# Moving table look-up work, first statistics and three gate/up blocks in a fused four-layer kernel

## The diff under test

In S4D, ScalarE copies the last sums out of PSUM first, then makes 3 leaves, copies the first sequence's rows into h, makes 2 leaves, and copies the second's (before: 3 leaves ahead of the sums, 5 behind them; 2 more are now made in attention). VectorE takes the statistics of the first layernorm at the end of S4D instead of at the start of attention, and GpSimd their inverse root; the 9 parts there go, and attention's first place has 15 instead of 7. Eight instead of 11 gate/up blocks of the first sequence stand within the second scan; block 8 comes right after the last state, block 9 after the transposes of the second sequence's features, block 10 near the end, before the second sequence's last. Features of the second sequence get a place of their own, so they need not wait for the first's blocks. The parts within the second scan go from 16 to 6; "last" has 4 instead of 10, and each of the 12 places behind it 4, where there were 11 of 2. Fillers WARM[0], WARM[8] and WARM[9] (3, 6 and 0) go.

```diff
-SUMS_PARTS = (5, 9)
-FIRST_PARTS = 7
+SUMS_PARTS = (6, 0)
+FIRST_PARTS = 15
...
-           [0, 1, 1, 1, 2, 1, 1, 2, 1, 2, 1, 1, 1, 1, 0, 0])
-LAST_PARTS = 10
-GATE_PARTS = 2
-
-WARM = (3, 10, 3, 0, 6, 2, 3, 10, 6, 0)
+           [0, 0, 0, 1, 0, 1, 0, 1, 0, 1, 0, 1, 0, 1, 0, 0])
+LAST_PARTS = 4
+GATE_PARTS = 4
+
+
+
+SCANNED, SHARED = 8, 10
+GATE_ORDER = [(0, k) for k in range(SHARED)] + [(1, k) for k in range(IB - 1)] + [(0, IB - 1), (1, IB - 1)]
+
+WARM = (0, 10, 3, 0, 6, 2, 3, 10)
...
+            inverse_root(eng, 0, C["mv1_r"], C["ve1"][:, :], C["rs1"][:, :], halves, None, C["rs1_r"])
...
-            lu.scalar_leaves(eng, ("powers", NCH - 1))
             evacuate(NCH - 1)
-            lu.scalar_leaves(eng, "sums")
+            lu.more_leaves(eng, 3)
             for c in range(NB):
                 eng.wait_ge(by_token, c + 1)
                 eng.activation(h[:, c], PS[:, c * T:(c + 1) * T, :], ACT.Copy).then_inc(h_done, 1)
+                if c == 0:
+                    lu.more_leaves(eng, 2)
...
-            lu.vector_parts(eng, "start of attention")
+            eng.wait_ge(h_done, 1)
+            statistics(eng, [h[:, 0, t, :] for t in range(T)], C["st1"], C["mv1"], C["ve1"], C["st1_s"], 0, C["mv1_r"])
...
+            lu.more_leaves(eng, 2)
             transposed_x(0)
...
-            stats_h(0)
             normalise(0)
...
-        fT = xn[:, :, :].rearrange("p t d -> p (t d)").rearrange("p (k s) -> p k s", k=KB)
+
+        fn = [xn, dt[:, 0].rearrange("p k s -> p (k s)").rearrange("p (t d) -> p t d", t=T)]
+        fT = [xn[:, :, :].rearrange("p t d -> p (t d)").rearrange("p (k s) -> p k s", k=KB), zT]
...
-            tanh(NB - 1, 0)
-            for k in range(IB):
-                if k + 1 < IB:
-                    tanh(NB - 1, k + 1)
-                lu.scalar_leaves(eng, ("gate", k))
+            tanh(SCANNED + 1)
+            for g in range(SHARED, NB * IB):
+                tanh(g)
+                if g > SHARED:
+                    lu.scalar_leaves(eng, ("gate", g - 1))
...
+            gated(SCANNED)
             lu.vector_parts(eng, "last")
-            for k in range(IB):
-                gated(last, k)
-                lu.vector_parts(eng, ("gate", k))
+            gated(SCANNED + 1)
+            for g in range(SHARED, NB * IB):
+                gated(g)
+                lu.vector_parts(eng, ("gate", g))
...
-            keep_warm(eng, PS, BB, ident, WARM[8])
+            gate_up(SCANNED)
             features_f(last)
-            keep_warm(eng, PS, GB + 1, ident, WARM[9])
-            for k in range(IB):
-                gate_up(last, k)
+            for g in range(SCANNED + 1, NB * IB):
+                gate_up(g)
```

More of the change, by code:

```diff
@@ L87, in lookup_plan @@
         counts += [(("states", i, n), N_PARTS[i][n]) for n in range(SS)]
-    counts += [("last", LAST_PARTS)] + [(("gate", k), GATE_PARTS) for k in range(IB)] + [("end", 9 * len(LCH))]
+    counts += [("last", LAST_PARTS)] + [(("gate", g), GATE_PARTS) for g in range(SHARED, NB * IB)] + [("end", 9 * len(LCH))]
     by, done = {}, 0
@@ L200, in vector_parts, with more_leaves @@
             self.parts += 1
+    def more_leaves(self, eng, n):
+        for _ in range(n):
+            self.one_leaf(eng, self.leaves_made // 8, LEAF_ORDER[self.leaves_made % 8])
+            self.leaves_made += 1
     def scalar_leaves(self, eng, place):
@@ L617, in attention_phase @@
         slot = sb("slot", [P, TOPK])
[L618 to L621, removed]
         st2 = sb("st2", [P, T, 6])
@@ L654, in attention_phase @@
         c_in, const_s = sem("c_in"), sem("const_s")
-        st1_s, mv1_r, rs1_r = sem("st1_s"), sem("mv1_r"), sem("rs1_r")
+        st1, mv1, ve1, rs1, st1_s, mv1_r, rs1_r = (C[n] for n in ("st1", "mv1", "ve1", "rs1", "st1_s", "mv1_r", "rs1_r"))
         st2_s, mv2_r, rs2_r = sem("st2_s"), sem("mv2_r"), sem("rs2_r")
@@ L709, in router @@
                 eng.tensor_tensor(h[:, i], h[:, i], yn[:, :, :], ALU.add).then_inc(hb_r, 1)
-            root_h(0)
             eng.memset(pt[:, :, :], 0.0).then_inc(pt_zero, 1)
@@ L1092, in _ @@
             wa_in = C["wa_in"]
-            keep_warm(eng, PS, 7, ident, WARM[0])
             eng.wait_ge(xn_r, 1)
@@ L1259, in scan_phase, with gate_place @@
         GATE = 4
-        assert GATE + IB < SS
+        assert GATE + SCANNED < SS
         a = PS[:, GB:GB + 2, :]
[L1265 to L1272, removed]
+        def gate_place(g):
+            shared = g < SHARED
+            banks, tiles, first = ((MB, MB + 1), th, 0) if shared else ((GB, GB + 1, BB, CB), bs, SHARED)
+            at = (g - first) % len(banks)
+            return banks[at], tiles[0:rows_of(GATE_ORDER[g][1]), at, :], max(g + 1 - len(banks), first if shared else 0)
         flat = lambda x: x.rearrange("p k s -> p (k s)")
@@ L1399, in transposed_f, with tanh @@
                 eng.wait_ge(t_f, (b + 1) * T)
[L1400 to L1407, removed]
+                eng.activation(by_tile(fT[b]), by_tile_of(FEATURES[b]), ACT.Copy).then_inc(f_r, 1)
+            def tanh(g):
+                bank, tile, through = gate_place(g)
+                eng.wait_ge(p_gu, g + 1)
                 if through:
                     eng.wait_ge(hh_r, through)
-                eng.activation(gate_tile(b, k), PS[0:m, gate_bank(b, k), 0:SEQ], ACT.Tanh, scale=0.5).then_inc(th_r, 1)
+                eng.activation(tile, PS[0:rows_of(GATE_ORDER[g][1]), bank, 0:SEQ], ACT.Tanh, scale=0.5).then_inc(th_r, 1)
             def step(i, p, front, back):
@@ L1421, in step @@
                         transposed_f(i - 1)
-                    if back and GATE <= n < GATE + IB:
-                        tanh(i - 1, n - GATE)
+                    if back and GATE <= n < GATE + SCANNED:
+                        tanh(n - GATE)
                     if front and n == 8:
@@ L1444, in _ @@
             run(step)
+            tanh(SCANNED)
             transposed_f(NB - 1)
             lu.scalar_leaves(eng, "last")
-            tanh(NB - 1, 0)
-            for k in range(IB):
-                if k + 1 < IB:
-                    tanh(NB - 1, k + 1)
-                lu.scalar_leaves(eng, ("gate", k))
+            tanh(SCANNED + 1)
[3 more added lines that the diff above has]
+                    lu.scalar_leaves(eng, ("gate", g - 1))
             lu.scalar_leaves(eng, "end")
@@ L1541, in normalise_f, with gated @@
                 eng.wait_ge(t_z, T * min(b + 2, NB))
[L1543 to L1549, removed]
+                normalised(eng, fn[b], h[:, b], mvf, rsf, fn_r, True)
+            def gated(at):
+                b, k = GATE_ORDER[at]
+                m = rows_of(k)
                 eng.wait_ge(th_r, at + 1)
@@ L1553, in gated @@
                     eng.wait_ge(hh_r, at)
-                t, bank = gate_tile(b, k), gate_bank(b, k)
+                bank, t, _ = gate_place(at)
                 eng.scalar_tensor_tensor(out=t, in0=t, scalar=1.0, in1=PS[0:m, bank, 0:SEQ],
@@ L1574, in step @@
                         normalise_f(i - 1, 1 - p)
-                    if back and GATE < n <= GATE + IB:
-                        gated(i - 1, n - GATE - 1)
+                    if back and GATE < n <= GATE + SCANNED:
+                        gated(n - GATE - 1)
                     if front and n == 5:
@@ L1632, in scatter, with features @@
                 ins.then_inc(p_sc, 1)
-            def features(bank, b, ready, out):
+            def features(bank, src, b, ready, out):
                 for t in range(T):
@@ L1638, in features @@
                     for k in range(KB):
-                        ins = eng.transpose(PS[:, bank + t, k * P:(k + 1) * P], xn[:, t, k * P:(k + 1) * P], ident[:, :])
+                        ins = eng.transpose(PS[:, bank + t, k * P:(k + 1) * P], src[:, t, k * P:(k + 1) * P], ident[:, :])
                     ins.then_inc(out, 1)
@@ L1644, in features_z @@
                 eng.wait_ge(h2_r, b + 1)
-                features(MB, b, zn_r, t_z)
+                features(MB, xn, b, zn_r, t_z)
             def projections(b):
@@ L1710, in features_f, with gate_up @@
                 eng.wait_ge(xb_r, min(b + 2, NB))
-                features(FEATURES[b], b, fn_r, t_f)
-            def gate_up(b, k):
-                at, m = b * IB + k, rows_of(k)
+                features(FEATURES[b], fn[b], b, fn_r, t_f)
+            def gate_up(g):
+                b, k = GATE_ORDER[g]
+                m = rows_of(k)
+                bank, _, through = gate_place(g)
                 eng.wait_ge(f_r, b + 1)
-                through = max(b * IB, at + 1 - len(GATES[b]))
                 if through:
@@ L1723, in gate_up @@
                         at_w = k * GU_BLOCK + (j * KB + kb) * m
-                        ins = eng.matmul(PS[0:m, gate_bank(b, k), j * SEQ:(j + 1) * SEQ], lu.w[:, at_w:at_w + m], fT[:, kb, :],
+                        ins = eng.matmul(PS[0:m, bank, j * SEQ:(j + 1) * SEQ], lu.w[:, at_w:at_w + m], fT[b][:, kb, :],
```

(12 more changed lines are left out.)

## What the kernel has to compute

```python
h = s4d_kernel(x, log_dt, B, A)                       # (16, 256, 512): sums of powers of 64 complex states
h = h + linear_attention(layernorm(h), wq, wk, wv, wo)
h = h + routed_ffn(layernorm(h), Wr, W1, W2)          # the best eighth of the tokens only
h = h + selective_scan(layernorm(h), ...)             # 16 states, x = a*x + b*u along 256 tokens
# last layer: weights from a table of 16 values, inner size 1376
n = layernorm(h); gate, up = n @ lut[gate_idx].T, n @ lut[up_idx].T
h = h + (silu(gate) * up) @ lut[down_idx].T
```

## Where the time went without the edit

| | |
|---|---|
| time, median of 2 runs | 566.52 us (561.83 and 571.21) |
| profiled execution, its own time and span of the slowest core | 565.98 us, 564.2 us |
| busy, share of span | TensorE 76%, VectorE 78%, ScalarE 52%, GpSimd 28% |
| 360.5 to 459.3 us | scan of the second sequence, by VectorE's first and last instruction of it |
| 400 to 440 us | TensorE 33.68 of 40 us busy, VectorE 39.33, granted clock 0.86 |
| 440 to 460 us | TensorE 20.00 of 20 us, VectorE 18.30, clock 0.81 |
| 480 to 500 us | TensorE 20.00 of 20 us, VectorE 18.38, clock 0.81 |
| 100 to 120 us | DMA engines 1.01 busy (share), 215 GB/s, TensorE 18.40 of 20, VectorE 10.86 |

### Profiler output for the unedited kernel

How to read it: one execution, slowest core, us unless ns; L and a number is a source line. 1 busy time by engine, 2 the same in 40 slices (tenths; PEclk the granted TensorE clock), 3 DMA queues, 4 the chain that set the end, 5 groups by cost and what they waited for, 6 DMA issues and landing times.

```text
span 564.2 us, 5634 instructions; the slowest of 8 cores (542.1 to 564.2 us)
## 1 busy us (share of the span) xinstructions
PE 428.1 (76%) x1934; PEld 288.8 (51%) x1934; DVE 441.4 (78%) x604; ACT 294.7 (52%) x392; POOL 156.4 (28%) x137
## 2 busy tenths in 40 slices
PE   0056675894899897879957565565968999999997
PEld 0056664642743744324435443454857867885442
DVE  4999996365779886468698979889999987968801
ACT  1168586590474352584765255644456428666400
POOL 5699500301004023000086543443533300000000
PEclk9997795886788887677995676575987888888887
DMA  5000002994011054112100000000101001100001
GB/s 154 1 1 1 1 28 109 255 240 154 1 37 37 1 209 127 46 49 52 37 1 1 0 2 0 0 0 2 37 2 37 2 0 38 38 20 1 0 0 74
DMA packets 9532, 25.31 MB, mean 45 GB/s; under 512 B 3744, under 2 KB 4384, under 8 KB 7968
## 3 DMA queue, kind: packets, MB, share of 16 engines
q1 hardware_dynamic: 9504, 24.96, 14.9%
HBM read 23.90 MB, written 1.05 MB: 44 GB/s over the span
## 4 chain that ended last, share of the span: by engine, by line
PE 32%; DVE 13%; issue 7%; ACT 3%; POOL 0%; DVEq 0%; ACTq 0%; POOLq 0%
PE PS L1724 14%; PE PS L1736 8%; DVE sc_states L1516 6%; PE PS L563 3%; PE PS L1704 2%; DVE sc_states L1524 2%; PE PS L1631 1%; DVE lu_leaf L188 1%; PE PS L1650 1%; DVE lu_w L188 1%; PE PS L1653 1%; PE PS L1672 1%; ACT PS L1394 1%; DVE lu_word L161 0%; DVE sc_du L1506 0%
## 5 line engine op out<-in xcount | busy, mean ns | idle before, releaser
L175 ACT ACTIVATE lu_leaf<-lu_word,lu_lut,lu_step 128x1024 f32<-128x1024 uint8 (+2 forms) x119 | 137.7, 1195 | 42.8 <-DVE lu_w L188 24.8
L1327 POOL TENSOR_TENSOR sc_states<-sc_du,sc_bs 128x1024 f32<-128x1024 f32 x32 | 80.0, 2520 | 104.8 <-ACT sc_bs L1382 71.3
L1724 PE MATMUL PS<-sc_xn,lu_w 128*128 128x256 f32 (+1 forms) x352 | 95.1, 438 | 1.1 <-ACT sc_xn L1400 1.1
L188 DVE COPY_PREDICATED lu_leaf<-lu_word,lu_leaf 128x1024 f32<-128x1024 uint8 (+2 forms) x68 | 87.6, 1334 | 2.3 <-PEq L598 2.3
L1724 PEld LDWEIGHTS PS<-sc_xn,lu_w 128*128 128x128 f32 (+1 forms) x352 | 76.9, 222 | 15.9 <-ACT sc_xn L1400 1.4
L188 DVE COPY_PREDICATED lu_w<-lu_word,lu_leaf 128x1024 f32<-128x1024 uint8 (+2 forms) x51 | 67.0, 1316 | 13.6 <-ACT lu_w L175 12.6
L1516 DVE TENSOR_TENSOR_SCAN sc_states<-PS,sc_states 128x512 f32<-128x512 f32 x64 | 74.5, 1206 | 1.3 <-ACT PS L1394 1.2
L1394 ACT ACTIVATE PS<-sc_dt,sc_A 128x256 f32<-128x256 f32 x128 | 54.8, 467 | 37.4 <-DVE sc_states L1516 37.2
L543 PE MATMUL PS<-s_QB,lu_w 128*32 128x64 f32 x512 | 35.8, 244 | 44.7 <-ACT s_QB L378 35.0
L543 PEld LDWEIGHTS PS<-s_QB,lu_w 128*32 128x32 f32 x512 | 35.4, 128 | 45.0 <-POOL lu_w L279 45.0
L1704 PE MATMUL PS<-ident,sc_states 128*128 128x128 f32 x256 | 47.8, 350 | 13.2 <-DVE sc_states L1524 13.2
(11 more groups left out here) (213 smaller groups left out, 581.3 us busy)
## 6 DMA issues: line engine op xcount, KB each, us to landing
lu_word<-in_idx SPq DMA_DIRECT2D x15, 512.0 KB, 3.6
wa<-in_w_attn SPq DMA_DIRECT2D x4, 1024.0 KB, 9.0
w<-in_W SPq DMA_DIRECT2D x4, 1024.0 KB, 23.8
wa<-in_W SPq DMA_DIRECT2D x4, 1024.0 KB, 9.7
out_h<-h SPq DMA_DIRECT2D x4, 256.0 KB, 2.1
ff_b<-in_b SPq DMA_DIRECT2D x2, 256.0 KB, 3.9
lu_word<-in_idx SPq DMA_DIRECT2D x1, 384.0 KB, 3.0
s_xc<-in_xc SPq DMA_DIRECT2D x1, 256.0 KB, 3.5
```

The lines of the kernel that those rows point to most:

```text
L175: eng.activation(out, self.bit(c, 0), ACT.Identity, bias=self.lut[:, 2 * j:2 * j + 1], scale=self.step16[:, j:j + 1]).then_inc(self.leaf_r, 1)
L188: eng.copy_predicated(part(to), self.bit(c, bit + 1), part(src)).then_inc(self.merged, 1)
L1327: eng.tensor_tensor(bu[:, n % RING], du[:, p], bs[:, n % RING, :].unsqueeze(1).broadcast_to([P, KB, SEQ]), ALU.mult).then_inc(bu_s, 1)
L1724: ins = eng.matmul(PS[0:m, gate_bank(b, k), j * SEQ:(j + 1) * SEQ], lu.w[:, at_w:at_w + m], fT[:, kb, :], start=(kb == 0), stop=(kb == KB ...
```

## Forecast, written ahead of the run

VectorE was taken to bound the second scan and TensorE the stretch after it; -3.5 - 14 + 5.4 = -12 us from the profiled 566, perhaps 2 to 3 us more: about 552. It predicted 551 us, between 542 and 560.

## Measured

Run time went down by 4.7%.

The changed kernel took 540.34 us (median of 12 runs, 538.76 to 545.39) against 566.71 us before (10 runs, 561.83 to 571.21): ratio 0.953, 95% interval 0.948 to 0.958. The profiled execution has a span of 537.0 us against 564.2.

The account below looks back on a forecast made before the run.

Parts of the forecast that it names:

- three terms: Start, second scan and tail: -3.5 - 14 + 5.4 = -12 us from the profiled 566.
- 2 to 3 us more at the start of attention: Start of attention: perhaps a further gain of 2 to 3 us, on top of the -12 us sum.
- The start: End of S4D into attention: VectorE waits for a look-up word whose queue starts 3.5 us earlier; counts 3.5 us, not 7.
- The second scan: VectorE, 96% busy, loses 10 parts and 3 gatings, 15 us or so; 14 us kept after waits.
- The tail: After the scan, TensorE the bound: three more blocks 12.7 us, less 6.3 fillers and 1 wait: 5.4 us more.
- The wait step: Tail: VectorE needs 5.4 us per block against TensorE's 4.2, but TensorE may run four blocks ahead and meets no wait.

## Afterwards

### Why the prediction was wrong

**The outcome in one sentence.** The kernel went from 566.7 to 540.3 us mainly because ten look-up parts (pieces of VectorE's background work on the last layer's weights) left VectorE's second scan: with only these ten put back, the changed kernel took 563.7 us (565.9 for the kernel before on the same chip). Without them that scan is 13 to 16 us shorter, and in the profile no core loses TensorE's full clock in the tail (all that follows the scan), which was worth 16.7 us to a core that had lost it.

**The forecast was 551 us, between 542 and 560.** It was on the right side, 11 us too high and 1.7 us outside its range. The sum had three terms, and 2 to 3 us more at the start of attention that stood on no row.

**The start, forecast -3.5 us and perhaps 2 to 3 us more, measured -3.0 in all.** The argument was that VectorE waits for a look-up word behind 8 MB of weights, so that only the earlier start of that queue counts and not the shorter S4D phase. This was right on the slowest core: the word came 2.9 us earlier and the wait in front of it grew from 3.24 to 5.12 us. The 2 to 3 us more did not show there. What was not seen is that with the earlier attention TensorE's clock is kept more often there: with the S4D part alone all 8 cores of the profile had 0.94 or more from 140 to 200 us (0.78 to 0.81 before), and six of them reached the second scan's statistics at 355 to 364 us instead of 368 to 375. As long as one core of the eight loses the clock later, the time does not show it: with that part alone the median was 556.7 us against 555.9.

**The second scan, forecast -14 us, measured -16.** VectorE was busy 96% of it, and the step named was that it loses ten parts, some of them stretched, and three gatings (the products behind a gate/up block, 0.84 us each), some of it lost to waits. The mechanism was right for the parts. Parts and blocks were then separated: eight blocks and 16 parts gave 86.5 to 88.6 us, ten blocks and 6 parts 72.8 to 74.5 us, eight blocks and 6 parts 73 to 75 us. Two blocks more or less change the scan by about 1 us; it was nearly all the parts.

**The tail, forecast +5.4 us, measured -8.3: this step failed.** Three blocks more at 4.2 us, less fillers and a wait, were priced with rows of a core whose clock stood at 0.81, and this clock was carried over to the changed kernel as if it belonged to the work. It did not. The slowest core before ran the tail at 0.81 in 99.3 us, and after the change the down products of all cores ran at 1.00: against a tail at full clock before, 82.6 us, the 91.0 us after are +8.4, and with the 16.7 us of the clock the sum is +8.4 - 16.7 = -8.3 us. The 13.7 us between forecast and measurement here more than explain the whole miss. The trace of before had the warning in it: its cores 6 and 7 ran the same 22 down products in 37.8 us where the others took 46.2, and these cores finished at 542 to 545 us of 564.

The wait step inside this term failed too. The forecast had TensorE meet no wait, because VectorE's 5.4 us for a block's parts and gating (by its own prices, four at 1.1 and 0.84, that is 5.2) stood against 4.2 us of TensorE with four blocks of room. At 3.5 us a block the room was used up, and TensorE waited 3.4 us at the last three blocks; with three parts a block instead of four the waits were gone and the tail was 86.9 us.

At equal clock the three measured terms make -3.0 - 16.0 + 8.4 = -10.6 us, close to the -12 of the forecast's sum; the other 16.7 us are the clock. How much of them a comparison shows depends on how often the kernel before loses its clock: on the chip of the comparison it took 561.8 us or more in all ten runs, but beside the experiments ten of its 21 runs took only 550 to 556 us.

**What keeps the clock.** The low level was granted as 0.81, and the same down products took 46.23 us at it and 37.78 at 1.00, a ratio of 0.82. The Trainium skill (TensorE: Matmul & The Clock Gate, Part 1, "Seeing it yourself") describes a peak-current limit of 13/16 of full speed, reached "once three cores of a die run dense matmuls" and taken by the whole die. The level agrees with 0.81 here. The rest does not agree in these runs: with three parts a block all 8 cores ran 82.7 us of products without a pause at 1.00, and where the clock of the tail fell it fell on pairs of neighbouring cores and not always on the die (cores 0 to 5 in the kernel before, cores 0, 1, 6 and 7 with the ten parts put back, 4 and 5 with the S4D part alone).

What is shown is how often the tail is slow. In the profiles of the four kernels with 16 parts in the second scan 12 of 32 tails were slow (6, 4, 0 and 2 of 8), in those of the six kernels with 6 parts none of 48. These are only ten executions, and cores fall in pairs, but the timed runs point the same way: each kernel with 6 parts had all its runs within 7 us, while each of the four others ranged over 9 to 21 us.

What is shown not to be the reason by itself, each in one profile and four or five timed runs: the light stretch at the scan's end (with fillers in it, the clock stayed), the waits in the tail (taken away, it stayed), and the number of blocks in the scan (ten, it stayed).

Whether the parts themselves bring TensorE's clock down, and how, is open, and one rival fits the traces as well. Counting pauses of 0.5 us and more, the longest stretch of the second scan that TensorE ran without one is 19.3 to 24.2 us on all cores of the four kernels with 16 parts, and 11.8 to 18.2 us on those of the six with 6 parts. One filler ahead of each block was meant to test this, but it left the pauses in place, and the longest stretch was 13.7 us. Putting the ten parts back also leaves fewer of them behind the scan. That ScalarE's leaves or the combined load of the engines matter was not tried.

### What to carry to other kernels

Before a stretch bound by TensorE is priced, compare its rows between all cores: if the same instructions take 37.8 us on some and 46.2 us on others, the slow price belongs to the clock and not to the work, and a change elsewhere may take it away or bring it back; give the forecast both sums. Where a scan on VectorE is the bound, background work in it costs nearly its full time (here ten parts of mostly 1.0 to 1.4 us each made the scan 13 to 16 us longer), and it belongs where another engine is the bound, in doses that fit the other's pace at its full clock (here three parts to a block of 3.5 us, not four). And before a filler is said to fill a pause, look in the trace whether the pause is gone.

### What the runs showed of the hardware

- Two cores with busy times alike to 0.07 us in each stretch from 442 to 472 us were granted 0.82 and 1.00 from then on, to the end 70 to 90 us later. In the profiles the fall comes in neighbouring pairs of cores. The lower clock costs 8.4 us on 22 down products that take 46.2 us with it.
- On the one core looked at, a short stretch at clock 0.50 (1.2 GHz) did not bring the full clock back: with the ten parts put back, core 0 was granted 0.81 before it, 0.50 in it, and 0.81, not 1.00, behind it. Windows of that core:

```profile
428.00:432.00 4.00, 3.95 (x21) 3.13 (x19) 3.13 (x3) 1.81 (x6) 0.33 (x1) 0.81 0.00 0
440.00:444.00 4.00, 1.63 (x9) 1.23 (x8) 3.96 (x5) 2.26 (x5) 0.00 (x0) 0.50 0.00 0
452.00:456.00 4.00, 4.00 (x21) 3.46 (x21) 3.24 (x6) 1.44 (x3) 0.13 (x1) 0.81 0.01 4
```

- One filler in each of eight states made the scan 7 us longer, 0.9 us each, the full length of a filler. TensorE has a pause of 0.78 us once in two of these states, behind an operand of ScalarE, and it kept its length: the fillers were added to TensorE's work and filled nothing.
